# A fused transformer block on one core: the loop over passes of four tiles written out, semaphores counted by ones, three double waits reordered

### What is the reference?

```python
w_eff = lora_and_codebook_quantised(weight, lora_A, lora_B, codebook)       # once
y  = x @ w_eff.T
n  = layernorm(y) * g + b
q, k, v = bitlinear(n, Wq), bitlinear(n, Wk), bitlinear(n, Wv)              # rows rounded to 8 bits
att = softmax(rope(q) @ rope(k).T / 4) @ v                                  # 32 heads, 8 key heads, within 32 tokens
x1 = x + bitlinear(att, Wo)
gates = top2_softmax(x1 @ Wr.T + 5 * one_hot(id))                           # 8 experts of rank 16
z  = x1 @ W.T + 2 * sum_experts(gates * (x1 @ A.T) @ B.T)
h  = silu(quant(rmsnorm(z)) @ Wg.T) * (quant(rmsnorm(z)) @ Wu.T)            # 1376 wide
out = x1 + quant(h) @ Wd.T
```

### What does the change do?

`rounds` no longer has a loop: all passes, -1 to 7, are written out, and every wait has a constant. Each semaphore group counts what it really counts per tile (`per_tile`, the sum of its steps), every `then_inc` on an engine adds 1, and `full` is gone. In `gates` and `hidden` on DVE the two waits change places. In `scores` on PE the wait for `k_bd` comes first, then the one for `q_T`, and the wait for the constants, already met long before, is dropped. In `pv0` and `pv1` on PE the wait for the zeroed `v_m` is done once per slot (for the first tile) and not ahead of each, and the copies into registers go. On ACT the wait for the zeroed `v_m` is likewise done for each slot's first tile. In `router` a `memset` of one column that stood between a wait and `V.max` is dropped.

```diff
         class Step:
-            def __init__(self, sem, before, n):
-                self.sem, self.before, self.n = sem, before, n
-                self.full = TICKS - before - n + 1
+            def __init__(self, sem, before, n, per_tile):
+                self.sem, self.before, self.n, self.per_tile = sem, before, n, per_tile
             def done(self, it, j=None):
-                j = self.before + (self.n if j is None else j)
-                return it * TICKS + j
+                return it * self.per_tile + self.before + (self.n if j is None else j)
...
-        def rounds(e, stage):
-            for i in (-1, 0):
+        def rounds(stage):
+            for i in range(-1, ITERS):
                 for s, k, ahead in ORDER:
-                    if i + ahead >= 0:
+                    if 0 <= i + ahead < ITERS:
                         stage(s, k, i + ahead)
-            with e.Fori(1, ITERS - 1) as i:
-                for s, k, ahead in ORDER:
-                    stage(s, k, i + ahead)
-            for s, k, ahead in ORDER:
-                if not ahead:
-                    stage(s, k, ITERS - 1)
...
-                    V.reciprocal(q_scale[s][:, 0:1], deq[s][:, 0:1]).then_inc(y_step.sem[s], y_step.full)
+                    V.reciprocal(q_scale[s][:, 0:1], deq[s][:, 0:1]).then_inc(y_step.sem[s], 1)
...
                     dve.wait_ge(l_step.sem[s], l_step.done(it, 1))
-                    V.memset(sm[:, 15:16], 0.0)
                     V.max(top8[s], logit[s]).then_inc(l_step.sem[s], 1)
...
                 if k == "gates":
+                    dve.wait_ge(l_exp.sem[s], l_exp.done(it))
                     dve.wait_ge(l_step.sem[s], l_step.done(it, 4))
-                    dve.wait_ge(l_exp.sem[s], l_exp.done(it))
...
                     if k == f"hidden{n}":
+                        dve.wait_ge(gu_tanh.sem[s], gu_tanh.done(it, n + 1))
                         dve.wait_ge(gu_mm.sem[s], gu_mm.done(it, 2 * n + 2) if n < 2 else gu_mm.phase_done(it))
-                        dve.wait_ge(gu_tanh.sem[s], gu_tanh.done(it, n + 1))
...
                 if k == "scores":
-                    pe.wait_ge(ld["consts"], 16)
+                    pe.wait_ge(kbd.sem[s], kbd.done(it))
                     pe.wait_ge(qT.sem[s], qT.done(it))
-                    pe.wait_ge(kbd.sem[s], kbd.done(it))
...
                 if k in ("pv0", "pv1"):
                     w2 = int(k[2])
-                    first_half, transposed, v_there = (
-                        n if isinstance(n, int) else pe.to_reg(n) for n in (pv_mm.done(it, 1), s_step.done(it), v_ev.phase_done(it)))
-                    pe.wait_ge(v_zero, 1)
                     if w2:
-                        pe.wait_ge(pv_mm.sem[s], first_half)
+                        pe.wait_ge(pv_mm.sem[s], pv_mm.done(it, 1))
                     else:
-                        pe.wait_ge(s_step.sem[s], transposed)
-                        pe.wait_ge(v_ev.sem[s], v_there)
+                        pe.wait_ge(s_step.sem[s], s_step.done(it))
+                        pe.wait_ge(v_ev.sem[s], v_ev.phase_done(it))
+                        if it == 0:
+                            pe.wait_ge(v_zero, 1)
...
-                    last.then_inc(qkv_mm.sem[s], qkv_mm.full)
+                    last.then_inc(qkv_mm.sem[s], 1)
```

More of the change, by code:

```diff
@@ L175, in phase @@
             for n in ns:
-                out.append(Step(group, before, n))
+                out.append(Step(group, before, n, sum(ns)))
                 before += n
@@ L330, in _ @@
             sp.wait_ge(delta_mm, 1)
-            rounds(sp, stage)
+            rounds(stage)
             for s in range(SLOTS):
@@ L393, in stage @@
                     pool.wait_ge(x_in.sem[s], x_in.phase_done(it))
-                    nc.gpsimd.tensor_tensor(x1[s][:, :], x1[s][:, :], xt[s][:, :], ALU.add).then_inc(x1_ok.sem[s], x1_ok.full)
+                    nc.gpsimd.tensor_tensor(x1[s][:, :], x1[s][:, :], xt[s][:, :], ALU.add).then_inc(x1_ok.sem[s], 1)
                 if k == "lora":
@@ L409, in stage @@
                     pool.wait_ge(h_step.sem[s], h_step.phase_done(it))
-                    nc.gpsimd.tensor_tensor(work[s][:, :], work[s][:, :], x1[s][:, :], ALU.add).then_inc(out_ok.sem[s], out_ok.full)
-            rounds(pool, stage)
+                    nc.gpsimd.tensor_tensor(work[s][:, :], work[s][:, :], x1[s][:, :], ALU.add).then_inc(out_ok.sem[s], 1)
+            rounds(stage)
         @block.scalar
@@ L500, in stage @@
                         last = A(v_out[:, :, e, :], v_in[:, :, e, :], ACT.Copy, scale=v_scale[s])
-                    last.then_inc(v_ev.sem[s], v_ev.full)
+                    last.then_inc(v_ev.sem[s], 1)
                 if k == "qk_T":
@@ L515, in stage @@
                       pair[s].rearrange("p (h n) -> p h n", h=2)[:, :, 0:256].rearrange("p h (r q) -> p h r q", r=R),
-                      ACT.Copy).then_inc(attT.sem[s], attT.full)
+                      ACT.Copy).then_inc(attT.sem[s], 1)
                 if k == "att":
@@ L528, in stage @@
                     act.wait_ge(x1T_mm.sem[s], x1T_mm.phase_done(it))
-                    A(prob[s][:, 0:D], B[0][:, :], ACT.Copy).then_inc(x1T_ok.sem[s], x1T_ok.full)
+                    A(prob[s][:, 0:D], B[0][:, :], ACT.Copy).then_inc(x1T_ok.sem[s], 1)
                 if k == "router":
@@ L545, in stage @@
                     act.wait_ge(zT_mm.sem[s], zT_mm.phase_done(it))
-                    A(wb, B[1][:, 0:D // 2].bitcast(i16), ACT.Copy, bias=-OFF).then_inc(zT.sem[s], zT.full)
+                    A(wb, B[1][:, 0:D // 2].bitcast(i16), ACT.Copy, bias=-OFF).then_inc(zT.sem[s], 1)
                 for n, (lo, hi) in enumerate(FCH):
@@ L561, in stage @@
                             ev = A(hid_bf[s][0:FL, FC - 1, :], src[0:FL, full - f0, :], ACT.Copy, bias=-OFF)
-                        ev.then_inc(hT.sem[s], hT.full if b else 1)
-            rounds(act, stage)
+                        ev.then_inc(hT.sem[s], 1)
+            rounds(stage)
         @block.vector
@@ L861, in stage @@
                     dve.wait_ge(d_mm.sem[s], d_mm.phase_done(it))
-                    V.scalar_tensor_tensor(w[:, :], B[0][:, :], sq[s][:, 1:2], down_s[:, :], ALU.mult, ALU.mult).then_inc(h_step.sem[s], h_step.full)
-            rounds(dve, stage)
+                    V.scalar_tensor_tensor(w[:, :], B[0][:, :], sq[s][:, 1:2], down_s[:, :], ALU.mult, ALU.mult).then_inc(h_step.sem[s], 1)
+            rounds(stage)
         @block.tensor
@@ L988, in stage @@
                     pe.wait_ge(attT.sem[s], attT.phase_done(it))
-                    turn(B[1], att_T[s], ident).then_inc(att_mm.sem[s], att_mm.full)
+                    turn(B[1], att_T[s], ident).then_inc(att_mm.sem[s], 1)
                 if k == "att_T":
@@ L999, in stage @@
                     pe.wait_ge(x1_ok.sem[s], x1_ok.phase_done(it))
-                    turn(B[0], x1[s], ident).then_inc(x1T_mm.sem[s], x1T_mm.full)
+                    turn(B[0], x1[s], ident).then_inc(x1T_mm.sem[s], 1)
                 if k == "router":
@@ L1015, in stage @@
                     pe.wait_ge(zq.sem[s], zq.done(it))
-                    turn_16(B[1], w).then_inc(zT_mm.sem[s], zT_mm.full)
+                    turn_16(B[1], w).then_inc(zT_mm.sem[s], 1)
                 for n, (lo, hi) in enumerate(FCH):
@@ L1025, in stage @@
                                           start=c == 0, stop=c == KC - 1)
-                            last.then_inc(gu_mm.sem[s], gu_mm.full if n == 2 and j else 1)
+                            last.then_inc(gu_mm.sem[s], 1)
                 if k == "h_T":
@@ L1040, in stage @@
                         last = MM(B[0][:, :], hid_bf[s][0:n, f, :], w_down[0:n, f, :], start=f == 0, stop=f == FC - 1)
-                    last.then_inc(d_mm.sem[s], d_mm.full)
-            rounds(pe, stage)
+                    last.then_inc(d_mm.sem[s], 1)
+            rounds(stage)
 _OUT = "out"
```

21 lines of the change are left out of this document (10 added, 11 removed).

### Where does the old version spend its time?

The page is one execution under the profiler, slowest core; times in us unless marked ns, Lnnn a source line. Parts: engine busy times, 40 slices in busy tenths (PEclk is TensorE's granted clock), DMA queues, the critical chain, the costliest instruction groups (busy, mean ns, idle before and its releaser), DMA issues.

```text
span 987.4 us, 20599 instructions
## 1 busy us (share of the span) xinstructions
PE 832.2 (84%) x7789; PEld 447.5 (45%) x7789; DVE 734.3 (74%) x1730; ACT 506.9 (51%) x1001; POOL 494.4 (50%) x517
## 2 busy tenths in 40 slices
PE   4213778999899989988998989898998899898995
PEld 1102435554555445444554455444544455345542
DVE  4888358877977688857885788668885788568774
ACT  2037326565556555645554565555564555455562
POOL 3014134376446753575366644665357536564374
PEclk9655689999999999999999999999999999899998
DMA  9027100002000210011001200111002100130000
GB/s 330 15 78 268 40 1 2 2 33 95 3 2 1 95 35 2 1 66 65 2 1 46 84 2 1 34 64 34 2 1 66 65 2 1 34 96 2 1 11 33
DMA packets 20392, 42.41 MB, mean 43 GB/s; under 512 B 2720, under 2 KB 3264, under 8 KB 19792
## 3 DMA queue, kind: packets, MB, share of 16 engines
q1 hardware_dynamic: 19968, 40.21, 11.8%
q0 software_dynamic: 336, 0.88, 0.4%
HBM read 32.69 MB, written 8.39 MB: 42 GB/s over the span
## 4 chain that ended last, share of the span: by engine, by line
PE 49%; DVE 23%; ACT 11%; issue 9%; POOL 4%; DMA 2%; SPq 0%; DVEq 0%; POOLq 0%; ACTq 0%
PE bank L937 10%; PE bank L1024 9%; PE bank L1007 6%; PE bank L984 4%; PE bank L1040 3%; PE bank L925 3%; PE bank L1013 3%; DVE small L769 2%; PE bank L1004 2%; PE bank L946 2%; DVE small L792 2%; DVE work L790 2%; ACT area L550 2%; DVE area L843 2%; PE bank L964 2%
## 5 line engine op out<-in xcount | busy, mean ns | idle before, releaser
L403 POOL TENSOR_TENSOR area<-area,up_s 128x512 f32<-128x512 f32 (+1 forms) x96 | 111.3, 1161 | 134.9 <-DVE area L839 134.5
L407 POOL TENSOR_TENSOR area<-area 128x512 f32<-128x512 f32 (+1 forms) x96 | 111.1, 1159 | 23.9 <-DVE area L843 19.8
L937 PE MATMUL bank<-w_eff,xT 128*128 128x512 f32 x256 | 115.9, 598 | 1.2 <-DVE down_s L733 0.8
L1007 PE MATMUL bank<-w_c,area 128*128 128x512 f32 x256 | 115.1, 592 | 0.0
L550 ACT ACTIVATE area<-area,small 128x512 f32<-128x512 f32 (+1 forms) x96 | 65.0, 677 | 85.5 <-DVE area L839 85.4
L839 DVE TENSOR_TENSOR area<-bank,gate_s 128x512 f32<-128x512 f32 (+1 forms) x96 | 60.2, 628 | 54.4 <-PE bank L1024 54.4
L1024 PE MATMUL bank<-w_up,work_bf 128*128 128x512 bf16 (+1 forms) x384 | 93.0, 364 | 8.3 <-issue 4.5
L1024 PE MATMUL bank<-w_gate,work_bf 128*128 128x512 bf16 (+1 forms) x384 | 92.1, 363 | 4.9 <-ACT work_bf L546 4.4
L1040 PE MATMUL bank<-w_down,area 128*128 128x512 bf16 (+1 forms) x352 | 83.8, 388 | 4.7 <-ACT area L559 4.7
L843 DVE SCALAR_TENSOR_TENSOR area<-area,bank 128x512 f32<-128x512 f32 (+1 forms) x96 | 60.5, 630 | 36.6 <-ACT area L550 36.1
L384 POOL TENSOR_TENSOR area<-area 128x640 f32<-128x640 f32 x32 | 49.3, 1540 | 55.6 <-DVE area L760 55.6
(11 more groups left out here) (192 smaller groups left out, 1864.6 us busy)
## 6 DMA issues: line engine op xcount, KB each, us to landing
xT<-in_x_T SPq DMA_DIRECT2D x32, 256.0 KB, 2.8
xt<-in_x_tok SPq DMA_DIRECT2D x32, 256.0 KB, 2.9
out<-work SPq DMA_DIRECT2D x32, 256.0 KB, 2.0
area<-in_ffn_wd SPq DMA_DIRECT2D x4, 688.0 KB, 8.5
area<-in_ffn_wg SPq DMA_DIRECT2D x10, 256.0 KB, 2.7
area<-in_ffn_wu SPq DMA_DIRECT2D x10, 256.0 KB, 2.9
area<-in_w_qkv SPq DMA_DIRECT2D x1, 1536.0 KB, 14.9
consts<-in_consts SPq DMA_DIRECT2D x1, 1034.0 KB, 5.1
```

The costliest lines, as they stand in the source:

```text
L403: nc.gpsimd.tensor_tensor(hid_u[s][:, lo:hi], hid_g[s][:, lo:hi], up_s[:, lo:hi], ALU.mult).then_inc(hid_ok.sem[s], 1)
L407: nc.gpsimd.tensor_tensor(hid_u[s][:, lo:hi], hid_u[s][:, lo:hi], hid_t[s][:, lo:hi], ALU.mult).then_inc(hid_ok.sem[s], 1)
L937: last = MM(B[1][:, :], xT[s][:, c, :], w_eff[:, c, :], start=c == 0, stop=c == KC - 1)
L1007: MM(B[0][:, :], x1T[s][:, c, :], w_c2[:, c, 0:D], start=c == 0, stop=False)
```

### How long did it take before?

| | us |
|---|---|
| median of 3 runs | 990.97 |
| lowest, highest | 989.33, 991.98 |
| profiled execution, its own time | 989.38 |
| its span, first to last instruction | 987.4 |

### What was predicted before the run?

No single engine was taken to own the time: a pass is PE's work plus some twenty short hand-off holes, and loop turns stop PE. 989.38 - 23.9 - 6.6 = 958.9, plus 1.1 for the median: 960 us, range 954 to 968.

### Faster or slower?

The edit saved 3.1% of the run time.

The changed kernel takes 960.51 us in the median of 4 runs (958.4 to 961.25), the kernel before 991.48 us on the same chip. The ratio is 0.9688, 95% interval 0.9666 to 0.971. The profiled execution took 960.4 us, 958.6 of it span. The forecast was 960, in a range of 954 to 968.

What follows compares the result with a forecast made beforehand.

Steps and rivals of the forecast that it cites:

- part 1: Writing out the loop over passes removes PE's five taken branches and their after-effects: 23.9 us saved, bounds 21 to 24.5.
- The clock falls: Behind stops of PE in the loop the granted clock drops towards 1.2 GHz; without stops no fall expected, about 3 us.
- The register arithmetic: Computing wait values in registers inside the loop costs 0.49 us a pass, 2.9 us over six.
- Parts 2 and 3: Counting semaphores by ones and reordering or dropping waits shortens PE's holes: 0.8 us a pass, 6.6 us, between 0 and 11.6.
- the holes near 297 and 298: Two small idle places of PE in pass 0, several lone waits ahead of them, taken to hold only 0.17 us together.
- Rival A: The loop goes but faster hand-offs between engines stay hidden, bringing 0: 965.5 us, some 967 for the median; chance 0.18.
- rival B: Hand-offs between engines bring their upper bound, 1.4 us a pass, 11.6 us in all: 953.9 us; chance 0.08.
- The memset at zero: Dropping the memset before V.max in router, on DVE, was taken as worth zero, between -60 and +70 ns four times a pass.
- Rival D: PE's stops are code fetches that straight code pays too; only arithmetic and hand-offs go: 979.9 us; chance 0.03.
- Rival E: Written out, the other engines fetch about 28 more code packets; with half exposed, 3.4 us each, 1006.5 us; chance 0.02.
- The 1.1 us added for the median: Addition to the summed 958.9 us because the median of runs before was 1.6 us above the profiled one.
- L964 comes every 102 us, all alike: Sign of being right: PE's score matmuls, once a pass, start at equal periods of 102 us from pass to pass.

Runs made afterwards that it cites:

- Experiment 5: The kernel before with only PE's passes written out, the other four engines keeping their loop: 971.2 us, ratio 0.98.
- experiment 6: The kernel before with SP, ACT, DVE and POOL written out and PE keeping its loop: 992.01 us, ratio 1.0012.
- experiment 9: The kernel before with two passes in the body of the hardware loop, so two taken branches per engine and not five: 978.82 us, ratio 0.9888.
- experiment 1: The kernel before with only the loop written out on all engines; counting, waits and memset as before: 970.08 us, ratio 0.9781.
- experiment 7: The changed kernel with SP starting the load of the next tile's x_T earlier, in stage qkv: 960.31 us, ratio 0.9689.
- experiment 8: The kernel before with all passes written out and the early load of the next tile's x_T, nothing else: 970.84 us, ratio 0.9797.
- experiment 10: The kernel before with passes written out and only PE's waits reordered (scores, pv0, pv1): 966.41 us, ratio 0.9759.
- experiment 2: The kernel before with passes written out and all semaphores counting by ones; double waits and memset as before: 963.69 us, ratio 0.9711.
- experiment 3: The kernel before with passes written out and double waits reordered and dropped; counting up to 16 and memset stay: 964.04 us, ratio 0.9722.
- experiment 4: The changed kernel with the memset ahead of V.max in router put back: 960.42 us, ratio 0.9678.
- experiment 11: The changed kernel with the early load of the next tile's x_T and the first four tiles' loads issued ahead of the rounds: 956.87 us, ratio 0.9669.

### Why the prediction came out, step by step

- **PE's taken branch stops the kernel** (part 1): right. Experiments 5 and 6 put nearly all of it on PE (18.8 us of 21.6, and nothing), and experiment 9 scales with the number of branches. No stop of that kind is left in the rounds.
- **The clock falls are a consequence of the stops**: right as far as runs can show. In the three kernels in which PE keeps a loop (before, 6, 9) the clock fell behind 5 of 12 taken branches; in the eleven profiles in which PE's rounds are straight it never fell between 151 and 940 us.
- **The size of part 1, 23.9 us**: the term that was mis-sized. Alone it measured 21.6, inside its own bounds of 21 to 24.5 (experiment 1, 970.1 where the sum says 965.5 and, with the median's surplus, 967). The step that failed is "as straight code they would take 6 x 102.79": the same six periods of experiment 1 take 619.69 us and not 616.74. The only straight period in the trace of before was an undisturbed one. In straight code some passes wait up to 1.2 us more, and a single pass could not show that. The wait for x_T is 3.3 us of this in the changed kernel (715.87 against 712.60 in experiment 7) and 2.6 of 3.8 in experiment 1 (experiment 8); the remaining 1.2 there are unexplained.
- **The register arithmetic, 0.49 us a pass**: it stood only in the check of part 1. Experiment 5 keeps it on four engines and shows 0.14. PE's own share was not tried by itself.
- **Parts 2 and 3, 0.8 us a pass**: right in kind, too small. They are 0.54 and 0.46, 1.00 in sum, 8.3 us against 6.6; in the medians the changed kernel lies 9.6 below experiment 1. I had held the holes near 297 and 298 to 0.17 and had taken off for shared chains; since the parts add up, that was not called for. PE's three named holes were sized well, 0.21 against 0.23 in experiment 10; where the rest of the 1.00 sits was not measured hole by hole. Rival A (hidden hand-offs) is excluded by experiments 2 and 3, rival B's 1.4 was too much.
- **The memset at zero**: right (experiment 4). `V.max` needs no lone wait.
- **Rival D**, that straight code pays for the pages as well: wrong in its size (periods of 102.8, not 106), but it may hold the grain that I left out: three of the four long periods have a page beside the load of x_T, which lands later there.
- **Rival E**, the other engines' code: no sign of a cost. They fetch less than I counted: q14 has 29 packets in the changed kernel where it had 14, 15 more and not 28. The page's rule on branches ("Runtime: NRT & Kernel Launch" of the Trainium skill, section Instruction fetch mechanics) fits PE's taken branches, 3.3 to 3.8 us each in experiment 6; the 108 ns of "Advanced Engine Details and Errata", section Control Flow Timing, hold for none of the engines here: PE is far above, DVE with 56 ns below.
- **The 1.1 us added for the median**: the changed kernel's median is 0.1 above its profiled run, where it was 1.6 before. With a sum of 958.9 that would have said 959. So it was luck that 960 came out so near: a saving put too large, one put too small and this addition offset one another.
- "L964 comes every 102 us, all alike" was wrong in the second half, and the unevenness led to the early load of x_T, 2.7 us less in experiment 11.

### What carries over to other kernels?

Where a trace holds the same work in two forms, take periods at one fixed place and subtract: that priced a change of 3% before it was built. But one undisturbed period is a lower bound and not a mean; ask which waits are met with no slack, since those turn any jitter into time. A semaphore step of one, and of two waits the late one written first, were worth 1% here for no work at all. A turn of the hardware loop was cheap (40 to 69 ns) on the four engines that issue at most some 200 counted instructions a pass, and dear (3.3 to 3.8 us) on PE with some 1900; it stayed as dear with a body twice as long (experiment 9). A short body on PE was not tried.

### What did the runs show that I had not expected?

A transfer of 256 KB that lands after 2.8 us lands after 4.1 when a page of code is fetched beside it; experiments 7 and 11 show that the wait for it, and not PE's own fetch, made the periods uneven, but that the page causes the delay is read from their times and wasn't tried by itself. And passes of some 953 weight loads and as many matmuls repeat to 0.03 us once no transfer is waited for: a period is a far sharper measure here than a median, which moved by up to 1.7 us for the kernel before from chip to chip.
